# Part of the set-up moved into its neighbours, and twelve places instead of seven in a final normalisation

## The diff under test

The block at the head of `sorted_program` is gone. Its read of `share`, the transposes and the copy to `invcnt` stand at the end of the set-up block; the coefficients are picked on GpSimd within the first stage, one type in each of its steps 0 to 7 and 40 to 47. GpSimd gathers the first four steps of edges (16 indirect DMAs) in the set-up block. In the gated layer the last four steps are not stored to `newT`; their transposed features and rows stay where they are, and are the first four places of the normalisation. Three further places are loaded with steps 0 to 2 in step 46 of the gated layer, and `gamma` and `beta` at its start. The normalisation works with twelve places and takes the last four steps first. To make room, buffers in the tensor `wide` lie in another order.

```diff
-        def last_phase(name, x3, row_w, by_partition):
+        def last_phase(name, x3, row_w, by_partition, places=None, held=0, fetched=(), gains=None):
+            step_w = NT * P
+            slot_w = step_w + NT * row_w
+            if places is None:
+                places = [(t[:, 0:step_w], t[:, step_w:slot_w].rearrange("p (j d) -> p j d", j=NT)) for t in
+                          (wide[:, a * slot_w:(a + 1) * slot_w] for a in range(SLOTS))]
+            slots = len(places)
+            updT, full = [u for u, _ in places], [f for _, f in places]
+            rows = [t[:, :, 0:D] for t in full]
...
+            for a, sem in enumerate(fetched):
+                loaded[held + a] = sem
...
+            gb_ld = f_ld
+            if gains is not None:
+                gb, gb_ld = gains
+            step_of = lambda g: ITERS - held + g if isinstance(g, int) and g < held else g - held
...
+                for a in range(ITERS % slots):
+                    body(ITERS // slots * slots + a, a, ITERS // slots)
+            def in_slot(engine, a, lap):
+                if a >= held:
+                    engine.wait_ge(loaded[a], lap * 32 + 32)
+                elif not first(lap):
+                    engine.wait_ge(loaded[a], lap * 32)
             with nc.Block() as block:
                 @block.sync
                 def _(sp):
-                    sp.dma_start(gb[:, 0:1], gamma).then_inc(f_ld, 16)
-                    sp.dma_start(gb[:, 1:2], beta).then_inc(f_ld, 16)
+                    if gains is None:
+                        sp.dma_start(gb[:, 0:1], gamma).then_inc(f_ld, 16)
+                        sp.dma_start(gb[:, 1:2], beta).then_inc(f_ld, 16)
                     def load(g, a, lap):
+                        if first(lap) and a < held + len(fetched):
+                            return
                         if not first(lap):
                             sp.wait_ge(stored[a], lap * 16)
-                        sp.dma_start(updT[a], newT[:, bass.ds(g * step_w, step_w)]).then_inc(loaded[a], 16)
-                        sp.dma_start(full[a], of_step(x3, g).rearrange(
+                        sp.dma_start(updT[a], newT[:, bass.ds(step_of(g) * step_w, step_w)]).then_inc(loaded[a], 16)
+                        sp.dma_start(full[a], of_step(x3, step_of(g)).rearrange(
                             "(p j) d -> p j d" if by_partition else "(j p) d -> p j d", p=P)).then_inc(loaded[a], 16)
...
-                        act.wait_ge(loaded[a], lap * 32 + 32)
+                        in_slot(act, a, lap)
...
-                            pe.wait_ge(res_s, g if a == 0 else g - 2)
+                            pe.wait_ge(res_s, g if a == 0 and slots % 3 else g - 2)
...
+        src_at = sb("src_at", P, BUFS, J, dt=I32)
+        invcnt, eps = sb("invcnt", P, TILES), sb("eps", P, 1)
+        early = [ctx.enter_context(nc.semaphore(f"early{a}")) for a in range(BUFS)]
+        index_0, shared, turned = sems("plan_index", "plan_shared", "plan_turned")
...
+                sp.dma_start(by_run.rearrange("p (c q) -> p c q", c=2),
+                             share_dram.rearrange("a (c p q) -> p c (a q)", c=2, p=HALF)).then_inc(shared, 16)
+                sp.wait_ge(shared, 16)
...
+                for e in range(BUFS):
+                    pool.tensor_copy(src_at[:, e, :], src_i[:, e * J:(e + 1) * J]).then_inc(index_0, 1)
+                for e in range(BUFS):
+                    pool.wait_ge(index_0, e + 1)
+                    for k in range(J):
+                        pool.indirect_dma_start(first_rows[:, e, k, 0:D], None, x,
+                                                bass.IndirectOffsetOnAxis(src_at[:, e, k:k + 1], 0)
+                                                ).then_inc(early[e], 16)
...
+                dve.memset(eps[:], EPS).then_inc(step, 1)
+                dve.wait_ge(turned, 1)
+                dve.tensor_copy(invcnt[:], psum[:, 5, 0:TILES]).then_inc(step, 1)
+                dve.wait_ge(step, 19)
...
+                pe.wait_ge(shared, 16)
+                for c in range(2):
+                    mm = pe.transpose(psum[:, 5, c * HALF:(c + 1) * HALF], by_run[:, c * P:(c + 1) * P],
+                                      ident[0:HALF, 0:HALF])
+                mm.then_inc(turned, 1)
...
+            places = [(newT_now[:, q], nx[:, q]) for q in (1, 2, 3, 0)]
+            assert spare_at + 2 * (step_w + rows_w) + step_w <= GX_AT and end_at + rows_w <= EDGES
+            for q in range(2):
+                here = spare_at + q * (step_w + rows_w)
+                places.append((spare(here, step_w), by_tile(spare(here + step_w, rows_w))))
+            places.append((spare(spare_at + 2 * (step_w + rows_w), step_w), by_tile(spare(end_at, rows_w))))
+            for here in (0, step_w + rows_w, 2 * (step_w + rows_w), spare_at - gx_w, GX_AT):
+                places.append((spare(here, step_w), by_tile(spare(here + step_w, rows_w))))
+            fetched = [own.enter_context(nc.semaphore(f"fetched{a}")) for a in range(3)]
+            gains = own_sb("gains", P, 4)
+            gains_ld = own.enter_context(nc.semaphore("gains_ld"))
...
-            ld, ld16, coef_s, tr_s, inv_s = sems("key_ld", "key_ld16", "key_coef", "key_tr", "key_inv")
-            with nc.Block() as block:
-                by_run = wide[0:HALF, 1024:1024 + 2 * P]
-                kind16, types, picked = (wide[:, 8704:8704 + TILES].bitcast(I32), wide[:, 9216:9216 + N_TYPE16 * R1],
-                                         wide[:, 9728:9728 + TILES * R1].rearrange("p (t b) -> p t b", b=R1))
-                @block.sync
-                def _(sp):
-                    sp.dma_start(by_run.rearrange("p (c q) -> p c q", c=2),
-                                 share_dram.rearrange("a (c p q) -> p c (a q)", c=2, p=HALF)).then_inc(ld, 16)
-                    sp.dma_start(kind16, type16).then_inc(ld16, 16)
-                    sp.dma_start(types, base_w.broadcast_to([P, N_TYPE16 * R1])).then_inc(ld16, 16)
-                    sp.wait_ge(ld, 16)
-                    sp.wait_ge(ld16, 32)
-                @block.tensor
-                def _(pe):
-                    pe.wait_ge(ld, 16)
-                    for c in range(2):
-                        mm = pe.transpose(psum[:, 0, c * HALF:(c + 1) * HALF], by_run[:, c * P:(c + 1) * P],
-                                          ident[0:HALF, 0:HALF])
-                    mm.then_inc(tr_s, 1)
-                @block.vector
-                def _(dve):
-                    dve.wait_ge(tr_s, 1)
-                    dve.tensor_copy(invcnt[:], psum[:, 0, 0:TILES]).then_inc(inv_s, 1)
-                    dve.memset(eps[:], EPS)
-                    dve.wait_ge(ld16, 32)
-                    pick_coefficients(dve, coef_s, kind16, types, picked)
-                    dve.wait_ge(inv_s, 1)
-            end_phase()
...
+                if kind == 0:
+                    ga, gathered = early, BUFS
...
-                        wait_apart(pool, s["index"], e.value + 1)
+                        wait_apart(pool, s["index"], e.value - gathered + 1)
...
+                    def pick_type(r):
+                        acc = coef[:, 0:TILES * R1].rearrange("p (t b) -> p t b", b=R1)
+                        if r == 0:
+                            pool.wait_ge(s["types"], 32)
+                        pool.wait_ge(s["pick"], 4 * r + 1)
+                        for b in range(R1):
+                            pool.tensor_scalar(picked[:, :, b], kind16, float(r),
+                                               types[:, r * R1 + b:r * R1 + b + 1], ALU.is_equal,
+                                               ALU.mult).then_inc(s["pick"], 1)
+                        pool.wait_ge(s["pick"], 4 * r + 3)
+                        for b in range(R1):
+                            pool.tensor_tensor(acc[:, :, b], acc[:, :, b], picked[:, :, b],
+                                               ALU.add).then_inc(s["pick"], 1)
...
+                    if kind == 0:
+                        pool.memset(coef[:, 0:TILES * R1], 0.0).then_inc(s["pick"], 1)
+                    for e in range(gathered, GATHERED):
...
+                        if kind == 0 and isinstance(i.value, int) and i.value < FIRST_STEPS:
+                            pick_type(i.value)
+                        if kind == 0 and isinstance(i.value, int) and FIRST_STEPS <= i.value < LAST:
+                            pick_type(i.value - (LAST - N_TYPE16))
...
+                    if kind == 0:
+                        sp.dma_start(kind16, type16).then_inc(s["types"], 16)
+                        sp.dma_start(types, base_w.broadcast_to([P, N_TYPE16 * R1])).then_inc(s["types"], 16)
...
+                    def fetch(i):
+                        updT, full = places[BUFS + i.value]
+                        sp.wait_ge(st[i.phase], 16)
+                        sp.dma_start(updT, newT[:, bass.ds(i.value * (NT * P), NT * P)]).then_inc(fetched[i.value], 16)
```

(97 more changed lines are left out.)

## The program it belongs to

```python
N_NODES, N_EDGES, DIM = 50000, 25000, 128

def _L0_gnn_ref(x, edge_index, edge_type, weight, root, bias):
    src, dst = edge_index
    h_src = x[src]
    out = x @ root + bias
    for r in range(8):
        mask = (edge_type == r).astype(x.dtype)
        agg = segment_sum(h_src * mask[:, None] @ weight[r], dst, num_segments=N_NODES)
        cnt = segment_sum(mask, dst, num_segments=N_NODES)
        out = out + agg / jnp.maximum(cnt, 1.0)[:, None]
    return out

def _L1_gnn_ref(x, edge_idx, edge_type, self_weight, bases, base_weights):
    # 16 relations; w_rel = sum over 2 bases of base_weights[rel, b] * bases[b]
    ...

def _L3_gnn_ref(x, ..., gamma, beta):
    ...                      # sigmoid attention on edges, then a GRU cell on the nodes
    h_new = (1.0 - z) * n + z * x
    mean, var = jnp.mean(h_new, axis=0), jnp.var(h_new, axis=0)
    return gamma * (h_new - mean) * jax.lax.rsqrt(var + 1e-5) + beta

h = relu(layernorm(x)); x = x + _L0_gnn_ref(h, edge_index, edge_type_8, ...)
h = relu(layernorm(x)); x = x + _L1_gnn_ref(h, edge_index, edge_type_16, ...)
h = relu(layernorm(x)); x = x + _L2_gnn_ref(h, edge_index, edge_attr_9, ...)
h = relu(layernorm(x)); x = x + _L3_gnn_ref(h, edge_index, ...)
```

## The kernel as it stood

| | |
|---|---|
| time, median of 3 runs (lowest to highest) | 2670.16 us (2667.82 to 2672.49) |
| profiled execution: its own time, its span | 2667.67 us, 2666.1 us |
| mean granted TensorE clock | 0.908 of full speed |
| busy share: TensorE, VectorE, ScalarE, GpSimd | 80%, 77%, 65%, 55% |
| DMA in all | 522.88 MB, 196 GB/s over the span |
| one store of a step to `newT`, issue to landing | 3.5 us (median) |

### One profiled run, no edit

The page is one execution under the profiler, slowest core; times in us unless marked ns, Lnnn a source line. Parts: engine busy times, 40 slices in busy tenths (PEclk is TensorE's granted clock), DMA queues, the critical chain, the costliest instruction groups (busy, mean ns, idle before and its releaser), DMA issues. The chain is left out here.

```text
span 2666.1 us, 57889 instructions
## 1 busy us (share of the span) xinstructions
PE 2122.4 (80%) x13342; PEld 1707.6 (64%) x13342; DVE 2051.0 (77%) x5000; ACT 1734.3 (65%) x4659; POOL 1458.1 (55%) x1927
## 2 busy tenths in 40 slices
PE   1689999999949999836766663799999999997554
PEld 0579999999849899835666663455555555554443
DVE  6569999999937788748999994588888788886332
ACT  0256665666639999836666661688888888885332
POOL 0567666666466666237777755765555555510221
PEclk9989999999979999969888886799999999998555
DMA  0456666666649999836887875455445544542998
GB/s 15 112 136 189 189 183 183 189 188 184 180 122 280 286 294 290 278 111 195 245 246 240 243 235 165 128 165 157 149 144 161 155 147 145 159 134 73 408 409 333
DMA packets 495817, 522.88 MB, mean 196 GB/s; under 512 B 56056, under 2 KB 410880, under 8 KB 495680
## 3 DMA queue, kind: packets, MB, share of 16 engines
q1 hardware_dynamic: 450208, 404.48, 48.4%
q0 software_dynamic: 45472, 116.88, 14.9%
HBM read 339.91 MB, written 181.24 MB: 195 GB/s over the span
## 5 line engine op out<-in xcount | busy, mean ns | idle before, releaser
L864 POOL DMA_INDIRECT wide<-x_w,src_at x392 | 378.8, 966 | 171.5 <-issue 81.5
L796 PE MATMUL psum<-wide,sel 128*128 128x128 f32 x2352 | 430.3, 293 | 25.5 <-POOL sel L766 11.6
L796 PEld LDWEIGHTS psum<-wide,sel 128*128 128x128 f32 x2352 | 359.1, 209 | 32.0 <-issue 21.8
L795 PE MATMUL psum<-w_all,nhT 128*128 128x128 f32 x1568 | 310.5, 280 | 34.1 <-DMA wide<-rows_later 16.9
L795 PEld LDWEIGHTS psum<-w_all,nhT 128*128 128x128 f32 x1568 | 240.1, 193 | 44.6 <-issue 19.3
L1415 POOL DMA_INDIRECT wide<-x_w,src_at x196 | 204.4, 1043 | 84.8 <-issue 44.8
L766 POOL TENSOR_SCALAR sel<-ids,rel_now 128x128 f32<-128x128 f32 x392 | 232.2, 605 | 20.1 <-POOL rel_now L760 10.1
L864 POOL DMA_INDIRECT wide<-in_x,src_at x196 | 189.6, 968 | 86.9 <-issue 45.8
L1415 POOL DMA_INDIRECT wide<-x_w,dst_at x196 | 199.3, 1017 | 64.5 <-issue 63.6
L1181 DVE TENSOR_TENSOR wide<-psum,wide 128x512 f32<-128x512 f32 x294 | 200.7, 683 | 42.5 <-PE psum L796 42.2
L834 DVE BATCH_NORM_STATS2 o_st<-wide 128x6 f32<-128x256 f32 x588 | 205.4, 411 | 0.4
(11 more groups left out here) (181 smaller groups left out, 5599.9 us busy)
## 6 DMA issues: line engine op xcount, KB each, us to landing
wide<-x_w SPq DMA_DIRECT2D x196, 520.0 KB
wide<-rows_later SPq DMA_DIRECT2D x1176, 64.0 KB
x_w<-wide SPq DMA_DIRECT2D x98, 520.0 KB
rows_later<-wide SPq DMA_DIRECT2D x147, 256.0 KB, 2.9
x_w<-wide POOLq DMA_DIRECT2D x49, 520.0 KB
wide<-rows_first SPq DMA_DIRECT2D x392, 64.5 KB
wide<-in_x SPq DMA_DIRECT2D x49, 512.0 KB
newT<-wide SPq DMA_DIRECT2D x49, 512.0 KB, 3.5
```

The costliest lines, as they stand in the source:

```text
L795: pe.matmul(o, nhT[:, c, j * P:(j + 1) * P], node_w, start=True, stop=False)
L796: mm = pe.matmul(o, sel[:, c, j, :], win[:, i.phase, c * J + j, 0:D], start=node_w is None, stop=True)
L864: pool.indirect_dma_start(gx_[:, e.phase, k, :], None, x_in, bass.IndirectOffsetOnAxis(src_at[:, a, k:k + 1], 0)).then_inc(ga[a], 16)
```

## Timing with the edit

The edit saved 1.3% of the run time.

The changed kernel takes 2635.18 us (median of 4 runs, 2633.92 to 2637.90) against 2669.59 us for the kernel before in the same comparison: a ratio of 0.987, with a 95% interval of 0.9858 to 0.9882, or 34.4 us less. The profiled execution took 2634.66 us and spans 2633.1 us, 33.0 us less than that of before. The forecast was 2621 us with a range of 2609 to 2637 us, so the time lies inside the range, near its upper end.

The account below looks back on a forecast made before the run. The prediction took the head as exposed, with nothing overlapping, and the normalisation at the tail as bound by DMA at 409 GB/s. Its terms, 23 + 9 - 4 + 21 = 49 us, gave 2621 us, between 2609 and 2637 us.

Parts of the forecast that it names:

- a separate block at the head: Head of the program, 44.86 to 70.11 us: nothing overlaps; 25.3 us go, an estimated 2.5 return, so about 23 us saved.
- gathers done earlier: First stage, weights' issue to first masking: 20.5 us waiting for first gathers shrink to an estimated 11, saving 9 us.
- picks of coefficients moved to GpSimd: First stage: some 3 us of GpSimd work each; steps 0 to 7 fall behind about 1.3 us a step, 4 us lost.
- no gathers are left: First stage, steps 40 to 47: without gathers, the picks on GpSimd cost nothing.
- the rival by which each operation would take 2.2 us: First-stage picks: GpSimd sets the pace, up to 62 us lost instead of 4, about 2679 us; chance of slower 0.03.
- GpSimd's lead: First stage, steps 0 to 7: it swallows part of the about 1.3 us a step GpSimd falls behind, leaving 4 us lost.
- The tail's term: Normalisation, bound by DMA: 7.4 MB less traffic saves 18 us, an earlier start some 3, together 21 us.

## Afterwards

### Why the prediction was right on the whole and wrong on the picks

The forecast, 2621 us within 2609 to 2637 us, was a sum of four terms: 23 us for a separate block at the head, 9 us for gathers done earlier, 4 us lost to picks of coefficients moved to GpSimd, and 21 us in the normalisation. Measured were 2635.18 us, against 2669.59 us before: 34.4 us of gain where the sum was 49. The time lies inside the range by 1.8 us. That is in part luck, since a gain at the head larger than forecast made up for some of what the picks, the tail and a loss in the second stage that had no term took away.

**The main cause of the gain, the head, was sized right.** In the kernel before, the coefficients and the read of the shares stood in a block of their own from 44.86 to 70.11 us, and TensorE, ScalarE and GpSimd together were busy for 0.6 us from 45 to 70 us. With its parts spread over the neighbours, the first stage's weights are issued at 46.43 us, 23.7 us earlier (forecast 23: of the block's 25.3 us, 2.5 were to come back, and 1.6 did). The first masking follows them after 10.3 us instead of 20.5, 10.2 us less (forecast 9), and with the gathers put back the kernel took 11.1 us more, with 20.9 us up to that masking. So the changed kernel is 33.9 us ahead at its first masking. The reasoning that held: in a stretch where the other engines have nothing to do, what is saved counts in full. Without the picks the changed kernel was still 33.5 us ahead at the last step of the first stage.

**The step that failed is the picks.** It was said that they lose 4 us in steps 0 to 7 of the first stage and nothing in steps 40 to 47, where no gathers are left. With the picks left out the kernel took 2622.18 us, 13.0 us less than the changed kernel (14.6 us by the distances from the kernel before in each comparison); the late ones make 5.3 to 7.0 us of that. Their own length was foreseen: 3.3 us for a type against an estimate of 3, so the rival by which each operation would take 2.2 us fell (they took 1.02 and 0.69 us). Two things were not.

First, GpSimd's lead swallowed less of the lag than was thought. Each of the eight steps with a pick asks 3.3 us of an engine that had 1.8 us idle a step in the kernel before (0.73 us ahead of its wide addition and 1.04 ahead of its selection matrix), so it falls behind by 1.5 us a step, by estimate some 12 us in all. Of that 7.6 us reached the end of the stage's early part: the lead over the kernel before (how much earlier the same step's residual addition starts) fell from 32.7 us at step 0 to 25.1 us at step 12, and it stood at 32 to 33 us there without the picks. In the three other traces with the early picks, those without the late picks, without the early gathers and with the tail as before, 5.0 to 7.0 us were lost from step 0 to step 13. How a late GpSimd spreads shows in step 7 of the changed kernel, in the timeline:

```profile
212.34 0.46 PE L832 MATMUL psum<-w_all,nhT 128*128 128x128 f32 x2 [2.68 <-issue]
...
224.64 0.21 DVE L888 RECIPROCAL wide<-o_sd 128x8 f32<-128x8 f32 x1 [4.75 <-ACT o_sd L880]
...
227.18 0.48 PE L832 MATMUL psum<-w_all,nhT 128*128 128x128 f32 x2 [0.94 <-POOL rel L806]
```

GpSimd ends its part of the selection matrices at 212.25 us, and TensorE starts the node sums (L832) that need it at 212.34, after 2.68 us of idle time (the bracket says "issue" here; a step later it names GpSimd). The edge products come behind the sums in TensorE's program. ScalarE's messages wait for those products, and the square root that VectorE needs comes behind the messages in ScalarE's program, so VectorE stands still for 4.75 us. So one late input holds up three engines, one behind the other.

Second, "no gathers are left" was true of steps 40 to 47 and beside the point, since those steps are short too. From step 44 on no edge work is left either, and in the kernel before the residual additions follow each other there by 5.8 to 7.5 us. TensorE already waits for GpSimd's remaining work there (3.1 us in four waits of the kernel before, from 715 to 750 us), and with the pick GpSimd needs 8.7 us a step:

```profile
705.13 2.53 POOL L803 TENSOR_SCALAR sel<-ids,rel_now 128x128 f32<-128x128 f32 x4 [0.22 <-POOL rel_now L797]
...
707.61 0.18 POOL L806 COPY rel<-rel_now 128x4 f32<-128x4 f32 x1
...
707.76 2.17 POOL L929 TENSOR_TENSOR wide<-wide,b_row 128x1024 f32<-128x1024 f32 x1
...
707.89 0.77 PE L832 MATMUL psum<-w_all,nhT 128*128 128x128 f32 x2 [3.90 <-POOL rel L806]
...
710.04 2.04 POOL L914 TENSOR_SCALAR wide<-wide 128x196 f32<-128x196 int32 x2
...
712.16 1.34 POOL L919 TENSOR_TENSOR coef<-coef,wide 128x196 f32<-128x196 f32 x2
...
713.46 0.20 POOL L797 TENSOR_TENSOR rel_now<-wide,rel 128x4 f32<-128x4 f32 x1
...
713.87 2.60 POOL L803 TENSOR_SCALAR sel<-ids,rel_now 128x128 f32<-128x128 f32 x4 [0.22 <-POOL rel_now L797]
```

The next selection matrix begins behind the pick, 8.7 us after the last one (705.13 to 713.87), and TensorE waited 3.90 us for the one at 705.13. With the late picks alone left out the kernel took 2629.83 us, 5.3 us less.

TensorE's clock makes these waits dearer. After the wait of 3.90 us the granted clock was 0.50 (1.2 GHz) from 708 to 711 us, and the node sums of four tiles took 3.6 us (707.89 to 711.46); at 1.00 (2.4 GHz) the like sums of the step before had taken 2.0 us (698.84 to 700.87). It was 0.50 again from 718 to 721.3 us, and 0.54 from 212.6 to 215.2 us, behind the wait of 2.68 us. In the kernel before (720 to 740 us) and in the run without the late picks (695 to 715 us) it stood at 1.00 in the last steps of the stage. So a part of what the picks cost is the clock and not the wait itself, by these two durations some 1.5 us in that one step.

**The tail's term was a little too large.** 21 us were forecast, 18 of them from 7.4 MB less traffic at 409 GB/s and 3 from the earlier start. With the normalisation put back as before the kernel took 18.2 us more. In the two traces, from the end of the gated layer's last statistics to the end, it is 209.7 us before and 191.5 us after. The last statistics and the first load of the normalisation, before and then after:

```profile
2455.86 0.51 DVE L1650 BATCH_NORM_STATS2 coef<-wide 128x6 f32<-128x336 f32 x1
...
2460.55 1.76 SPq L333 DMA_DIRECT2D wide<-newT  x1
```

```profile
2441.12 0.51 DVE L1727 BATCH_NORM_STATS2 coef<-wide 128x6 f32<-128x336 f32 x1
...
2443.30 0.34 SPq L356 DMA_DIRECT2D wide<-newT  x1
```

The parts: the first load is issued 1.7 us after those statistics instead of 4.2; the stretch at full DMA, counted from the first load's issue, falls from about 189 us (2460.55 to 2650) to 172 us (2443.30 to 2615); but the transfers run at 356 to 376 GB/s from 2455 to 2470 us, where GpSimd issues eleven stores in a row (2452.57 to 2464.25) and no load is issued from 2449.63 to 2460.90 us. And the last store is issued 7.9 us after the DMA engines are no longer full (2615 to 2622.90) where it was 5.5 us before (2650 to 2655.47). That the drain is longer the traces show; what in the twelve places makes it longer wasn't tried.

**Left open.** The terms as measured, 23.7 + 10.2 - 13.0 + 18.2, make 39.1 us, and the kernel gained 34.4 us. 4.3 us of the rest appear in the second stage, which took 346.0 us against 341.7 us, though nothing was changed in its program. Moving the two buffers of gathered rows and node rows alone made no difference (ratio 1.0001, 0.9991 to 1.0011), so it isn't their place. The five traces with the changed head took 344.6 to 349.1 us there and the three without it 340.5 to 343.5 us; whether something else in the change does it or the spread of that stage from run to run isn't settled.

### What to carry to other kernels

Work that is moved from an exposed stretch into a running loop is paid for by the engine that takes it: compare what it needs a step with that engine's idle time a step (here 3.3 us against 1.8), and look at the short steps at the end of the loop as well as the long ones. Of 19.1 us of VectorE work that came off the head, 13 to 15 us came back, since the engine that took the work over was nearly full in those steps. The savings in a stretch where the other engines wait (32 us forecast, 33.9 measured) and in the bytes of a stretch that DMA fills (21 forecast, 18.2 measured) could be read off the rows to within 3 us.

### What the runs showed that had not been expected

The same picks keep GpSimd busy nearly three times as long as they kept VectorE. The groups by line, of VectorE in the kernel before and of GpSimd in the changed kernel (busy us and mean ns behind the bar):

```profile
L268 DVE TENSOR_TENSOR coef<-coef,wide 128x196 f32<-128x196 f32 x32 | 10.2, 359 | 0.5
L264 DVE TENSOR_SCALAR wide<-wide 128x196 f32<-128x196 int32 x32 | 8.9, 320 | 0.6
```

```profile
L914 POOL TENSOR_SCALAR wide<-wide 128x196 f32<-128x196 int32 x32 | 32.6, 1019 | 2.6
L919 POOL TENSOR_TENSOR coef<-coef,wide 128x196 f32<-128x196 f32 x32 | 21.5, 694 | 1.3
```

19.1 us became 54.1 us: the addition takes 1.9 times as long, the comparison with a product 3.2 times. The Trainium skill (GPSIMD Engine Reference, section "Elementwise — side-by-side cycle accounting") gives 1.96 times VectorE's time for an addition of two tensors on GpSimd, measured with 2,048 float32 elements. The trace agrees for the addition (694 against 359 ns, 1.9 times), while the comparison lies well above it.

TensorE's clock in the normalisation stood at 0.50 (1.2 GHz) nearly throughout. In the changed kernel it rose to 0.81 from 2450 to 2455 us and to 1.00 (2.4 GHz) from 2455 to 2465 us; from 2450 to 2460 us the filled places kept TensorE busy for 4.73 to 5.00 of each 5 us. It was 0.56 from 2465 to 2470 us, where TensorE did nothing, and 0.50 afterwards. The DMA engines were full all the while (a share of 1.01 to 1.03), and no run shows that the faster clock brought anything there.
